# Projection weights loaded in quarters, and the first three units of each weight taken quarter by quarter

### What is the reference?

```python
xn = layernorm(x)                                   # x: (4, 4096, 1024)
q = _ln(silu(xn @ Wq).reshape(B, L, H, D), q_g, q_b)
kv = silu(xn @ Wkv)
k = _ln(kv[..., :C].reshape(B, L, H, D), k_g, k_b)
v = kv[..., C:]
# attention in a window of 17, soft width and sharpness from silu(xn @ Wwin + bwin)
out = x + silu(attn(q, k, v) @ Wout) + ffn(xn)      # ffn: 1024 -> 4096 -> 1024, fixed point, piecewise GELU
```

### What does the change do?

Each of the three weight loads becomes four loads of 256 rows of the weight, with a semaphore each, and the small load of Wwin moves behind all of them. TensorE takes units 0, 1, 2 together: the first quarter's products of all three, then the second quarter's, and so on; units 4, 5, 6 and units 8, 9, 10 likewise. Units 3, 7, 11 and all from 12 on are as before. What stood between these units on TensorE (the transposes due at steps 5, 6, 9 and 10, those of x tile 4 among them) now comes behind the group. The order on the other engines is not changed.

```diff
--- before.py
+++ after.py
@@ -117,7 +117,8 @@
         s_id = sem("s_id")
         s_const = sem("s_const")
         s_set = sem("s_set")
-        s_w = [sem("s_wq"), sem("s_wk"), sem("s_wv")]
+        s_w = [[sem("s_wq%d" % i) for i in range(4)], [sem("s_wk%d" % i) for i in range(4)],
+               [sem("s_wv%d" % i) for i in range(4)]]
         s_wwin = sem("s_wwin")
         s_w2b = sem("s_w2b")
         s_b2 = sem("s_b2")
@@ -311,18 +312,23 @@
 
             @blk.gpsimd
             def _(gp):
-                gp.dma_start(out=wq[:].rearrange("p (kc j) -> p kc j", j=E),
-                             in_=Wq.rearrange("(kc p) j -> p kc j", p=128)).then_inc(s_w[0], 16)
-                gp.dma_start(out=wk[:].rearrange("p (kc j) -> p kc j", j=E),
-                             in_=Wkv.rearrange("(kc p) j -> p kc j", p=128)[:, :, 0:E]).then_inc(s_w[1], 16)
-                gp.dma_start(out=wv[:].rearrange("p (kc j) -> p kc j", j=E),
-                             in_=Wkv.rearrange("(kc p) j -> p kc j", p=128)[:, :, E:2 * E]).then_inc(s_w[2], 16)
-                gp.dma_start(out=wwinb[:].rearrange("p (kc j) -> p kc j", j=2 * H),
-                             in_=Wwin.rearrange("(kc p) j -> p kc j", p=128)).then_inc(s_wwin, 16)
+                def w_load(p, qr):
+                    w, src, j0 = (wq, Wq, 0) if p == 0 else ((wk, Wkv, 0) if p == 1 else (wv, Wkv, E))
+                    gp.dma_start(out=w[:, 2 * qr * E:2 * (qr + 1) * E].rearrange("p (kc j) -> p kc j", j=E),
+                                 in_=src.rearrange("(kc p) j -> p kc j", p=128)[:, 2 * qr:2 * qr + 2, j0:j0 + E]
+                                 ).then_inc(s_w[p][qr], 16)
+
+                for qr in range(4):
+                    w_load(0, qr)
                 gp.memset(cg0[:], -48.0)
                 gp.memset(cg1[:], -47.75)
                 gp.memset(cex[:], 1e-5 / 65536.0)
                 gp.memset(cep[:], 1e-5).then_inc(s_set, 1)
+                for p in (1, 2):
+                    for qr in range(4):
+                        w_load(p, qr)
+                gp.dma_start(out=wwinb[:].rearrange("p (kc j) -> p kc j", j=2 * H),
+                             in_=Wwin.rearrange("(kc p) j -> p kc j", p=128)).then_inc(s_wwin, 16)
                 for b in range(17):
                     gp.wait_ge(p_var, b + 1)
                     for k, u in enumerate(pair_units(b)):
@@ -537,6 +543,40 @@
                     pe.wait_ge(x_n, t + 1)
                     transposes(ev_x[t], xn[t % 2], rows_of(t))
 
+                def products(i, kc):
+                    p, t = unit(i)
+                    w = (wq, wk, wv)[p]
+                    lhs = xnT[:, kc * T + t * 128:kc * T + (t + 1) * 128] if t < NT else xnhf[:, kc * 16:(kc + 1) * 16]
+                    for s in range(2):
+                        ins = pe.matmul(slot(i)[0:rows_of(t), s * 512:(s + 1) * 512], lhs,
+                                        w[:, kc * E + s * 512:kc * E + (s + 1) * 512],
+                                        start=(kc == 0), stop=(kc == EC - 1))
+                    return ins
+
+                def project(i):
+
+                    if i < 12 and i % 4 in (1, 2):
+                        return
+                    if i < 12 and i % 4 == 0:
+                        for qr in range(4):
+                            pe.wait_ge(s_w[i // 4][qr], 16)
+                            for u in range(i, i + 3):
+                                if qr == 0:
+                                    pe.wait_ge(t_cp, ev_x[unit(u)[1]] + 1)
+                                    if u >= 3:
+                                        pe.wait_ge(p_silu, u - 2)
+                                products(u, 2 * qr)
+                                ins = products(u, 2 * qr + 1)
+                                if qr == 3:
+                                    ins.then_inc(p_mm, 1)
+                        return
+                    pe.wait_ge(t_cp, ev_x[unit(i)[1]] + 1)
+                    if i >= 3:
+                        pe.wait_ge(p_silu, i - 2)
+                    for kc in range(EC):
+                        ins = products(i, kc)
+                    ins.then_inc(p_mm, 1)
+
                 pe.wait_ge(s_id, 16)
                 for t in range(4):
                     x_transposes(t)
@@ -544,21 +584,7 @@
                     if i % 3 == 1 and 4 <= (i + 2) // 3 <= 16:
                         x_transposes((i + 2) // 3)
                     if i < NU:
-                        p, t = unit(i)
-                        w = (wq, wk, wv)[p]
-                        m = rows_of(t)
-                        if i in (0, 4, 8):
-                            pe.wait_ge(s_w[p], 16)
-                        pe.wait_ge(t_cp, ev_x[t] + 1)
-                        if i >= 3:
-                            pe.wait_ge(p_silu, i - 2)
-                        for kc in range(EC):
-                            lhs = xnT[:, kc * T + t * 128:kc * T + (t + 1) * 128] if t < NT else xnhf[:, kc * 16:(kc + 1) * 16]
-                            for s in range(2):
-                                ins = pe.matmul(slot(i)[0:m, s * 512:(s + 1) * 512], lhs,
-                                                w[:, kc * E + s * 512:kc * E + (s + 1) * 512],
-                                                start=(kc == 0), stop=(kc == EC - 1))
-                        ins.then_inc(p_mm, 1)
+                        project(i)
                     if i == NU:
                         pe.wait_ge(s_wwin, 16)
                         pe.wait_ge(p_silu, 48)
```

### What does the profiler show before the change?

How to read it: one execution, slowest core, us unless ns; L and a number is a source line. 1 busy time by engine, 2 the same in 40 slices (tenths; PEclk the granted TensorE clock), 3 DMA queues, 4 the chain that set the end, 5 groups by cost and what they waited for, 6 DMA issues and landing times.

```text
span 924.6 us, 17469 instructions; the slowest of 8 cores (913.3 to 924.6 us)
## 1 busy us (share of the span) xinstructions
PE 776.2 (84%) x5740; PEld 380.9 (41%) x5808; DVE 635.4 (69%) x838; ACT 583.1 (63%) x817; POOL 371.0 (40%) x265
## 2 busy tenths in 40 slices
PE   0798988898913556866999799999999999999998
PEld 0344444444413456422333244444444444444443
DVE  3394788888839898244788575877888677685522
ACT  1497788888844566563777576666676766667300
POOL 1141323322367451425887644434443444444100
PEclk9999999999965555789999899999999999999999
DMA  8973243332349922695444532342523324242792
GB/s 186 189 110 114 68 104 91 93 95 58 69 83 151 160 72 71 109 168 146 151 145 129 161 118 84 91 149 77 163 80 115 125 86 155 81 126 88 185 336 108
DMA packets 80952, 113.06 MB, mean 122 GB/s; under 512 B 7744, under 2 KB 56896, under 8 KB 80608
## 3 DMA queue, kind: packets, MB, share of 16 engines
q1 hardware_dynamic: 62768, 83.48, 29.1%
q0 software_dynamic: 15072, 25.23, 18.3%
q10 hardware_dynamic: 3024, 3.24, 1.0%
HBM read 116.15 MB, written 29.39 MB: 157 GB/s over the span
## 4 chain that ended last, share of the span: by engine, by line
PE 38%; DMA 15%; POOL 2%; DVE 2%; issue 2%; SPq 0%; ACT 0%; DVEq 0%; POOLq 0%; ACTq 0%
PE PA L904 21%; PE PB L879 16%; DMA res<-xe 8%; DMA xe<-xm 4%; POOL xe L1045 2%; DMA out<-xe 2%; DMA xe<-res 2%; DVE ghi L936 1%; DVE yo L970 0%; DMA w2t<-w2b 0%; DVE hm L979 0%; POOL ghi L1047 0%; PE PT L889 0%; DVE xt L951 0%; SPq L814 0%
## 5 line engine op out<-in xcount | busy, mean ns | idle before, releaser
L1047 POOL TENSOR_TENSOR ghi<-ghi,glo 128x512 f32<-128x512 f32 x128 | 193.4, 1511 | 196.6 <-ACT ghi L1021 196.6
L879 PE MATMUL PB<-xnT,w1t 128*128 128x512 bf16 x1003 | 241.4, 381 | 5.8 <-DVE hm L979 2.8
L1003 ACT ACTIVATE ix<-PB,b1i 128x512 bf16<-128x512 f32 x128 | 88.0, 688 | 155.6 <-PE PB L879 110.7
L979 DVE SCALAR_TENSOR_TENSOR hm<-PB,b1s,ix 128x512 int32<-128x512 f32 x128 | 96.2, 751 | 98.3 <-ACT ix L1003 91.1
L879 PEld LDWEIGHTS PB<-xnT,w1t 128*128 128x128 bf16 x1024 | 100.4, 98 | 127.7 <-issue 9.5
L936 DVE SCALAR_TENSOR_TENSOR ghi<-hm,ghi 128x512 f32<-128x512 int32 x128 | 120.3, 940 | 23.8 <-POOL ghi L1047 23.8
L332 POOL TENSOR_TENSOR sv<-sv,bmean 128x1024 f32<-128x1024 f32 (+1 forms) x33 | 62.0, 1896 | 179.9 <-DVE bvar L379 179.9
L904 PE MATMUL PA<-w2t,hidA 128*128 128x512 bf16 x502 | 122.3, 383 | 6.7 <-DMA w2t<-w2b 6.0
L940 DVE SCALAR_TENSOR_TENSOR yq<-glo,ghi 128x512 int32<-128x512 f32 x128 | 93.9, 734 | 0.2
L1018 ACT ACTIVATE glo<-ix,cg 128x512 f32<-128x512 bf16 x128 | 91.2, 712 | 0.3
L1021 ACT ACTIVATE ghi<-ix,cg 128x512 f32<-128x512 bf16 x128 | 91.2, 712 | 0.0
(11 more groups left out here) (110 smaller groups left out, 1110.0 us busy)
## 6 DMA issues: line engine op xcount, KB each, us to landing
w2t<-w2b SPq DMA_DIRECT2D x100, 256.0 KB, 2.9
xr<-xm SPq DMA_DIRECT2D x16, 512.0 KB, 7.9
w2b<-w POOLq DMA_DIRECT2D x16, 512.0 KB, 6.3
w1t<-w POOLq DMA_DIRECT2D x8, 1024.0 KB, 18.9
xe<-xm SPq DMA_DIRECT2D x32, 256.0 KB, 3.1
res<-xe SPq DMA_DIRECT2D x32, 256.0 KB, 2.9
w2big<-w2b SPq DMA_DIRECT2D x14, 512.0 KB, 11.5
vw<-v_s SPq DMA_DIRECT2D x32, 192.0 KB, 3.7
```

The source lines that it names most:

```text
L879: ins = pe.matmul(ps1(g), w1t[:, (i // 4) * 4096 + kc * 512 + (i % 4) * 128:(i // 4) * 4096 + kc * 512 + (i % 4 + 1) * 128], xnT[:, kc * T ...
L979: v.scalar_tensor_tensor(hm[g % 3][:], ps1(g), b1s[:, i:i + 1], ix[g % 3][:], ALU.add, ALU.subtract).then_inc(f_hm, 1)
L1003: a.activation(ix[g % 3][:], ps1(g), AF.Identity, bias=b1i[:, g % FC:g % FC + 1], scale=1.0).then_inc(f_ix, 1)
L1047: gp.tensor_tensor(ghi[g % 3][:], ghi[g % 3][:], glo[g % 3][:], ALU.subtract).then_inc(f_dg, 1)
```

### How fast was the old version?

| quantity | value |
|---|---|
| time, median of 3 runs | 929.66 us (927.34 to 931.81) |
| profiled execution, its own time | 926.11 us |
| its span, slowest core | 924.6 us (cores 913.3 to 924.6) |
| TensorE matmul busy | 776.2 us (84%) |
| VectorE / ScalarE / GpSimd busy | 635.4 / 583.1 / 371.0 us |
| 15 to 20 us, 25 to 30 us: DMA share | 1.10, 1.06 |
| 40 to 60 us: PE / DVE / ACT busy | 19.86 / 18.17 / 16.50 us of 20 |
| 60 to 80 us: PE / DVE / ACT busy | 15.77 / 17.98 / 16.36 us of 20 |

### What happened to the run time?

New time over old: 1.0104, so slower.

| | before | after |
|---|---|---|
| median of the runs | 929.26 us (927.34 to 931.81) | 939.79 us (936.79 to 941.78) |
| ratio to before, 95% interval | | 1.0104 (1.0074 to 1.0134) |
| span of the slowest core | 924.6 us | 938.4 us |
| unit 12 starts on TensorE, median of 8 cores | 84.4 us | 95.0 us |
| first matmul of the attention block, median of 8 cores | 263.2 us | 273.3 us |

The kernel is slower by 10.5 us, and the traces hold all of it ahead of unit 12: 10.6 us there, 10.2 us at the first matmul of the attention block, 10.5 us in the time. Some executions of every kernel ran in a slower state of the chip, and the ratios leave these out. Lines L551, L536, L500 and L508 of the new kernel are what L558, L530, L494 and L502 were.

A forecast was written before the change was run, and what follows sets the result against it. The prediction took the first 90 us as binding, where TensorE, ScalarE and VectorE share three PSUM slots with little slack. Unit 12 5 us later plus 1.5 us for pace summed to 6.5 us, giving 936 us, range 930 to 942.

The forecast's parts named there:

- A shift in the first 90 us passes to the end: TensorE, ScalarE and VectorE share three PSUM slots with little slack; a shift there passes through to the kernel's end.
- TensorE starts earlier, and nothing is won by it: Units 0 to 2: start about 25 us, finish near 38 instead of 42.3 us, but unit 0 ends at about 36 as before.
- Unit 3's SiLU was to come some 1 us earlier: ScalarE saves only its 1.41 us wait for unit 2; unit 3's SiLU moves from 48.2 to some 47 us.
- The strongest way to the other side, 925 us: Slack of VectorE and ScalarE in first steady tiles absorbs bubbles, early start survives, 4.7 us won; faster 0.07.
- Unit 6 waits for unit 3's SiLU, and unit 4's SiLU is 4 us later: Unit 6's first quarter waits, units 4 to 6 queue behind; unit 4 ends at about 55.5 us, its SiLU 4 us later.
- the forecast was 48 us: TensorE, units 4 to 6: the time from which the matmuls held up by unit 3's SiLU go on.
- 40 matmuls at 0.22 us each: TensorE from 48 us, rest of units 4 to 6 at unit 9's pace; unit 4 ends at about 55.5 us.
- Unit 12 starts 5 us later, and 1.5 us more for pace: Delays through units 4 to 10 start unit 12 5 us later; TensorE's new pauses may cost 1.5 us more in pace.
- 6.5 us in the sum: Whole kernel: total slowdown, from unit 12 starting 5 us later and 1.5 us more for TensorE's pace.
- unit 10 end near 80 us: Unit 10 waits for unit 7; v units 8 to 10 end near 80 us, ScalarE has no unit from 73 to 78.
- TensorE's old wait of 4.13 us for x tile 4 absorb a part: Before unit 12: TensorE's old 4.13 us wait absorbs part of the delay of x tile 4's root on ScalarE.
- The forecast of 936 us: Whole kernel time: 936 us, range 930 to 942; faster 0.07, same 0.28, slower 0.65.

### Why was the prediction right, and where its size was off?

**The main cause.** The change makes the kernel 10.5 us slower (929.3 to 939.8 us, ratio 1.0104) because TensorE takes three units of a weight quarter by quarter. The first of the three then ends after 40 matmuls in place of 16, which is 5.2 us later at the full pace of 0.216 us, and ScalarE, which takes the units in order, has nothing to do until it ends. TensorE's waits for the third unit's PSUM slot come on top: 4.17 us in the group of units 4 to 6 and 3.38 us in that of units 8 to 10. ScalarE stood idle for 7.58 us before unit 4 and 6.75 us before unit 8. With two units interleaved and the third taken alone, and Wk and Wv loaded whole, the kernel took 929.5 us (ratio 0.9974, interval 0.9937 to 1.0012); with all three interleaved and the same loads it took 940.6 us (ratio 1.0109).

Between these two runs both things differ, when the first unit ends and whether a slot is waited for. For the group of units 4 to 6 the cores tell them apart. With Wk and Wv whole and three units interleaved, core 3 had no wait for a slot in this group. It is to be set beside core 3 of the run with the same loads in which only units 0 to 2 were interleaved; both waited 3.2 us for Wk. Interleaved, unit 4's SiLU came at 54.77 us in place of 50.11 us, and unit 12 at 94.0 us in place of 85.6 us. So the late end of the first unit makes ScalarE late in this group without any wait for the slot. In the group of units 8 to 10 every core waited for the slot (3.1 to 4.8 us), and how its share divides between the wait and the late end no run tells. Three units interleaved with a fourth slot free were not tried.

**A shift in the first 90 us passes to the end: right for the change.** Unit 12 started 10.6 us later, the attention block 10.2 us, and the kernel ended 10.5 us later. Smaller shifts did not always pass in full: with units 4 to 6 and 8 to 10 one by one and only the transposes moved behind them, unit 12 was 6.4 us late, the attention block 4.7 us, and the time 0.24% (0.04 to 0.44%).

**TensorE starts earlier, and nothing is won by it: right.** TensorE started at 25.2 us instead of 29.6 us on the slowest cores. But unit 0's products are spread over the group, so its SiLU came no earlier: by the medians of the cores at 37.1 us, against 35.7 us before. Unit 3's SiLU was to come some 1 us earlier and came 0.2 us earlier. With the first group interleaved, Wk and Wv whole and the rest one by one, the kernel took the same time as before (ratio 1.0005, interval 0.9969 to 1.0040). The strongest way to the other side, 925 us, rested on slack that would keep the early start, and no run showed it.

**Unit 6 waits for unit 3's SiLU, and unit 4's SiLU is 4 us later: right, too small.** TensorE went on at 47.53 us, and the forecast was 48 us. Unit 4's SiLU was 5.2 us later on the slowest cores (51.20 to 56.44 us) and 6.8 us later by the medians. The prediction wrote of 40 matmuls at 0.22 us each, but that is the rest of the whole group; unit 4 ends after 32 of them, which took 8.6 us where the full pace gives 6.9 us. The first 20 after the pause took from 47.53 to 53.53 us, 0.30 us each, at a granted clock of 0.70 to 0.73: the pause costs clock as well. The Trainium skill says this too ("TensorE: Matmul & The Clock Gate", section "HAM oscillation — how this bites in real kernels"): when matmuls wait for data, the gate falls back to half clock and the next stretch starts cold. The traces here agree for the longer pauses: the granted clock is 0.65 to 0.73 behind the waits of 4.17 and 3.38 us and in unit 11, and 0.55 behind the wait of 2.61 us. Behind the wait of 0.82 us ahead of unit 3 the full pace held (3.61 us for the unit).

**Unit 12 starts 5 us later, and 1.5 us more for pace: the terms that were mis-sized.** On the slowest cores unit 12 started 9.5 us later, against 6.5 us in the sum. From the first projection to unit 12 TensorE stood idle for 15.4 us in place of 4.1 us, and took 54.5 us for the same matmuls in place of 51.8 us. So the pauses added 11.2 us, the earlier start took back 4.3 us, and the pace cost 2.6 us. The first two are to be set against the 5 us, and make 6.9 us; the third is to be set against 1.5 us. The pace cost less than the slow stretches of the new kernel suggest (1.9 us in unit 11 alone), since the kernel before had slow stretches too: a granted clock of 0.81 from 42.3 to 55.2 us, and 4.6 us for unit 10.

The prediction had unit 10 end near 80 us (82.4 us measured), and let TensorE's old wait of 4.13 us for x tile 4 absorb a part. That wait shrank to 1.76 us, but two waits came that the prediction didn't have, both for ScalarE's copies of transposed tiles, which stand in its order behind the late SiLUs: 2.61 us before unit 8 and 2.62 us before unit 11. The transposes of x tile 4 now stand behind the group, and the root that they need stands on ScalarE behind the SiLU of unit 8, which the group made late (67.9 to 81.2 us, median of the cores). With the group of units 8 to 10 taken one by one, the rest as in the change, unit 12 came at 91.3 us in place of 95.0 us, and the kernel took 934.5 us (ratio 1.0070).

The forecast of 936 us lay 3.8 us below the measured time. Its direction rests on a mechanism that the runs bear out, that ScalarE runs dry behind the interleaved units; that the sum came so near is in part luck, since it had neither of the waits for ScalarE's copies.

**What the prediction didn't see: splitting Wk and Wv costs too, but hidden.** With the loads in quarters and the units one by one, TensorE waited 2 to 8 us for Wk, and the kernel took 931.7 us (ratio 1.0043, interval 1.0017 to 1.0068). In the change no core waits for Wk: the slot's wait stands in the same place. With all three units interleaved and Wk and Wv whole, the loss was still there (ratio 1.0109). The two costs lie over each other, and don't add up. Why Wk is late is open. Whole, but issued as late as its first quarter (4.7 us) and behind the four loads of Wq, it landed at 44.7 us on core 1, so neither the later issue nor the split of Wq explains the 51.5 us. The quarters move the same bytes, and smaller loads or nine more completions were not tried apart.

### What carries over to other kernels?

Interleaving units over a late operand makes them end together, so reckon when the first of them ends and what the consumer of the results does until then. Here 24 more matmuls ahead of the first result cost 10 us in all, together with the waits that they brought, and 12 more cost nothing. The early start of the producer was worth 4.3 us on its own engine and nothing in the time. Look also whether every unit's output slot is free at the start of the group: with three slots in rotation, an in-order engine that opens the third unit stops for the consumer with the first two unfinished. And where two causes delay the same instruction, undo each of them with the other in place and with it gone.

### What did the runs show of the hardware?

Loads of 512 KB in place of 2 MB delivered the second weight late: with the units one by one its last quarter landed on core 1 at 51.5 us, and the whole weight in the kernel before at 45.4 us, at the same number of bytes; the first weight landed as early as before. The Trainium skill's page "DMA: Bandwidth & Descriptors", section "Bandwidth", advises transfers of 1 MiB or more for most of the peak. This case agrees in direction, but shows the loss on the later weights alone, and no run tells whether the size is the cause. And on the slowest core of the kernel after, TensorE's pauses of 4.17, 2.61, 3.38 and 2.62 us were each followed by 3 to 6 us at a mean granted clock of 0.55 to 0.73, its pauses of 0.82 and 1.76 us were not; in the kernel before the granted clock was 0.81 for 12.9 us without a pause.
